# A graph layer's third source comparison, made by ScalarE in two passes of 512-column pieces

**Profiler page.** The page is one execution under the profiler, slowest core; times in us unless marked ns, Lnnn a source line. Parts: engine busy times, 40 slices in busy tenths (PEclk is TensorE's granted clock), DMA queues, the critical chain, the costliest instruction groups (busy, mean ns, idle before and its releaser), DMA issues.

```text
span 920.7 us, 52644 instructions
## 1 busy us (share of the span) xinstructions
PE 839.9 (91%) x22178; PEld 705.3 (77%) x22178; DVE 808.8 (88%) x2851; ACT 489.1 (53%) x1481; POOL 668.8 (73%) x650
## 2 busy tenths in 40 slices
PE   3988888998999998999999999999999999999955
PEld 1444677887888887888888888888888888888845
DVE  7967589999999999989899999999998989999924
ACT  2897545555555554555555555555554555555520
POOL 7277477777777777777777777777777777777760
PEclk9999989999999999999999999999999999999977
DMA  8889622322223222222322333223332333233212
GB/s 258 341 313 369 213 75 77 79 76 75 78 76 81 77 77 77 77 77 78 77 77 78 93 85 78 77 77 82 89 86 57 93 81 80 76 79 77 76 27 70
DMA packets 43766, 96.41 MB, mean 105 GB/s; under 512 B 15806, under 2 KB 15928, under 8 KB 43530
## 3 DMA queue, kind: packets, MB, share of 16 engines
q1 hardware_dynamic: 22844, 70.58, 21.7%
q0 software_dynamic: 19776, 20.29, 12.6%
q10 hardware_dynamic: 910, 2.16, 0.8%
HBM read 63.78 MB, written 29.20 MB: 101 GB/s over the span
## 4 chain that ended last, share of the span: by engine, by line
PE 67%; DVE 14%; issue 6%; DMA 5%; POOL 4%; ACT 2%; SPq 1%; DVEq 1%; POOLq 0%; ACTq 0%
PE ps L1457 24%; PE ps L1475 20%; PE ps L1499 7%; DVE u L1092 5%; PE ps L1511 4%; POOL u L594 3%; PE ps L1285 3%; PE ps L1346 2%; DMA u<-rel_dram 2%; PE ps L1375 2%; DVE u L1081 1%; PE ps L1329 1%; DVE spill_hot L944 1%; PE ps L1335 1%; DMA table<-u 1%
## 5 line engine op out<-in xcount | busy, mean ns | idle before, releaser
L594 POOL DMA_INDIRECT u<-table,row_idx x543 | 569.1, 1048 | 174.3 <-issue 163.7
L752 ACT CAST u<-ps 128x384 bf16<-128x384 f32 (+1 forms) x630 | 275.4, 479 | 292.5 <-PE ps L1457 288.2
L1457 PE MATMUL ps<-parts,u 128*128 128x192 bf16 x3430 | 321.0, 247 | 0.1
L1457 PEld LDWEIGHTS ps<-parts,u 128*128 128x128 bf16 x3430 | 275.6, 98 | 13.8 <-issue 10.7
L1475 PE MATMUL ps<-u 32*64 32x272 bf16 (+1 forms) x14560 | 266.0, 278 | 9.4 <-issue 9.0
L1092 DVE TENSOR_SCALAR u<-iota_key,z_sb 128x272 bf16<-128x272 f16 x1190 | 261.5, 288 | 13.9 <-DVE win_x L989 7.6
L1475 PEld LDWEIGHTS ps<-u 32*64 32x64 bf16 x14560 | 205.6, 105 | 49.5 <-issue 31.8
L1081 DVE TENSOR_SCALAR u<-u,node_id 128x2048 bf16<-128x2048 f16 (+1 forms) x210 | 155.7, 767 | 20.5 <-DMA u<-rel_dram 17.8
L769 ACT COPY u<-ps 128x272 f32<-128x272 f32 (+3 forms) x280 | 94.0, 422 | 66.2 <-PE ps L1475 65.5
L1499 PE MATMUL ps<-u,w_cat 128*64 128x136 f32 x1120 | 82.2, 285 | 1.7 <-ACT u L769 1.5
L1109 DVE TENSOR_TENSOR accT<-accT,u 128x17 f32 (+1 forms) x363 | 61.0, 168 | 23.2 <-ACT u L769 14.8
(11 more groups left out here) (159 smaller groups left out, 696.0 us busy)
## 6 DMA issues: line engine op xcount, KB each, us to landing
u<-rel_dram SPq DMA_DIRECT2D x70, 544.0 KB
table<-u SPq DMA_DIRECT2D x24, 1024.0 KB, 5.8
u<-table,row_idx POOLq DMA_INDIRECT x543
rel_dram<-rel_row SPq DMA_DIRECT2D x70, 4.2 KB
out<-h_sb SPq DMA_DIRECT2D x3, 224.0 KB
out<-h_sb ACTq DMA_DIRECT2D x3, 224.0 KB
u<-rows_dram,idx_h POOLq DMA_INDIRECT x40, 4.8
msg_x<-table,spill_row POOLq DMA_INDIRECT x35
```

What stands on the lines that cost most here:

```text
L594: pool.indirect_dma_start(out=msg_p[:, b, j, :], out_offset=None, in_=table, in_offset=bass.IndirectOffsetOnAxis(ap=row_idx[:, j, m:m + 1] ...
L752: act.copy(msg_s[:, u % MB, 0:width, :].rearrange("p q c -> p (q c)"), ps[gather_bank(u)][:, 0:width * ROW]).then_inc(s_gev, 1)
L1457: last = pe.matmul(there, hot[:, n % HRING, t - q * SK, q * P:(q + 1) * P], parts[:, t, :], start=t == blocks[0], stop=t == blocks[-1])
```

**Starting point.**

| | kernel before |
|---|---|
| median of three runs | 921.18 us |
| profiled execution | 922.6 us, span 920.7 us |
| granted TensorE clock, mean | 0.976 of full speed |
| TensorE matmul busy | 839.9 us (91%) |
| VectorE busy | 808.8 us (88%) |
| GpSimd busy | 668.8 us (73%) |
| ScalarE busy | 489.1 us (53%) |
| chain of waits: TensorE, VectorE, DMA, ScalarE | 67%, 14%, 5%, 2% |
| comparison passes on VectorE (L1081) | 155.7 us, 210 passes |

**Computes.**

```python
def _L0_gnn_ref(feat, weight, src, dst, etypes):
    h_src = feat[src]
    msg = jnp.zeros((h_src.shape[0], weight.shape[2]), dtype=feat.dtype)
    for r in range(num_rels):
        mask = etypes == r
        msg = msg + h_src * mask[:, None].astype(feat.dtype) @ weight[r]
    return jax.ops.segment_sum(msg, dst, num_segments=feat.shape[0])

h = jnp.maximum(_layernorm(x, axis=-1), 0.0)
x = x + _L0_gnn_ref(h, L0_gnn_weight, src, dst, edge_type_16)
```

**Modification.** The comparison k = 2 of every pair leaves VectorE. ScalarE makes it in four pieces of 512 columns, each by two passes: |bc - node| into a buffer `away`, then relu(1 - away) into `hot`. Both wait for the pass before. Pieces 0 and 1 for pair n+1 stand in ScalarE's program behind the messages of the first third of pair n and ahead of `take_sums`; pieces 2 and 3 stand behind the messages of the second third. TensorE's gather and the broadcast that reuses a `bc` buffer wait for the pieces as well. Two small constants are made by GpSimd, and some buffers are laid over each other to make room.

```diff
+    AWAY = 512
@@
+        away = sb("away", [P, AWAY], F16)
+        minus_id, one = sb("minus_id", [P, 1]), sb("one", [P, 1])
@@ def spread_rel(g)
                 if g >= BCR:
                     sp.wait_ge(s_hot, g - BCR + 1)
+                    sp.wait_ge(s_ahot, 4 * (g - BCR + 1))
@@ ScalarE
+            compared = [0]
+
+            def last_source_hots(n, parts_of):
+
+                k, there = SK - 1, (NT - SK + 1 + SK - 1) // SK * P
+                if parts_of[0] == 0:
+                    act.wait_ge(s_bc[n % BCR], 16 * (n // BCR + 1))
+                    if n == 0:
+                        act.wait_ge(s_minus, 2)
+                    if n >= HRING:
+                        act.wait_ge(s_gat, GB * (n - HRING + 1))
+                for i in parts_of:
+                    a, b = i * AWAY, min((i + 1) * AWAY, there)
+                    if compared[0]:
+                        act.wait_ge(s_ahot, compared[0])
+                    act.activation(away[:, 0:b - a], bc[:, n % BCR, a:b], ACT.Abs, bias=minus_id[:, 0:1]).then_inc(s_away, 1)
+                    compared[0] += 1
+                    act.wait_ge(s_away, compared[0])
+                    act.activation(hot[:, n % HRING, k, a:b], away[:, 0:b - a], ACT.Relu, bias=one[:, 0:1], scale=-1.0).then_inc(s_ahot, 1)
+
+            last_source_hots(0, (0, 1, 2, 3))
             for i, (n, c) in enumerate(STREAM):
                 if i and spill_placed(*STREAM[i - 1]) is not None:
                     take_spilled(spill_placed(*STREAM[i - 1]))
                 take_messages(n, c)
+                if n + 1 < NPR and c < 2:
+                    if n == 0 and c == 0:
+                        act.wait_ge(s_fl_h, 1)
+                    last_source_hots(n + 1, ((0, 1), (2, 3))[c])
                 if c == 0 and n >= 1:
                     take_sums(n - 1)
@@ VectorE, source_hots(n, k)
+                if k == SK - 1:
+                    return
@@
-                if k == SK - 1:
+                if k == SK - 2:
                     last.then_inc(s_hot, 1)
@@ TensorE, gather(n, c)
                     if q == 0:
                         pe.wait_ge(s_hot, n + 1)
+                        pe.wait_ge(s_ahot, 4 * (n + 1))
```

More of the change, by code:

```diff
@@ L276, in gnn_program @@
         min_h, max_h, base_h = sb("min_h", [HT, 1]), sb("max_h", [HT, 1]), sb("base_h", [HT, 1], I32)
-        src_h, typ_h, dst_h = (sb(n, [HT, P]) for n in ("src_h", "typ_h", "dst_h"))
+        nat_h = sb("nat_h", [P, 3 * P])
+        src_h, typ_h, dst_h = (nat_h[0:HT, i * P:(i + 1) * P] for i in range(3))
         idx_h, key_h = sb("idx_h", [P, HT], I32), sb("key_h", [P, HT])
         iota_early = sb("iota_early", [P, HKEYS], F16)
-        res_h = sb("res_h", [P, 2, HT // 2 * HW])
+        assert HT * HW <= 3 * P
+        res_h = nat_h[:, 0:HT * HW].rearrange("p (a c) -> p a c", a=2)
+        away = sb("away", [P, AWAY], F16)
+        minus_id, one = sb("minus_id", [P, 1]), sb("one", [P, 1])
         root = sb("root", [P, 1])
@@ L382, in gnn_program @@
             sem(f"s_{n}") for n in ("src_b", "typ_b", "dst_b", "nat_b", "turn_b", "turned_b", "base_b", "row_b"))
+        s_ahot, s_away, s_minus = sem("s_ahot"), sem("s_away"), sem("s_minus")
         s_done, s_oT, s_half, s_res = sem("s_done"), sem("s_oT"), sem("s_half"), sem("s_res")
@@ L551, in _ @@
             pool.wait_ge(s_const, 16)
+            pool.iota(minus_id[:, :], [[1, 1]], base=-(SK - 1) * P, channel_multiplier=-1,
+                      allow_small_or_imprecise_dtypes=True).then_inc(s_minus, 1)
+            pool.memset(one[:, :], 1.0).then_inc(s_minus, 1)
             for k in range(8):
```

**Effect.** The kernel now needs 40.8% more time.

The changed kernel takes 1303.54 us (median of 4 runs, 1296.98 to 1307.09), the kernel before 923.62 us beside it: a ratio of 1.408, 95% interval [1.404, 1.413], or 380 us more. The span of the profiled execution is 1295.2 us, the mean granted clock 0.86 of full speed (0.976 before).

The account below looks back on a forecast made before the run. TensorE bounds the kernel before, a closed one-pair loop through ScalarE and the broadcast after. Steps of 15.1 us plus 0.3 give 15.4 us a pair; (15.4 - 10.83) x 67 = 306, so 921 + 306 = 1227 us, range 1170 to 1280.

Parts of the forecast that it names:

- the way: Direction for the whole kernel: slower by over 1%, given 96%; within 1% 2%, faster by over 1% 2%.
- the loop: ScalarE's in-order queue, from one relation row's copy through its broadcast, passes and copies to the next: 15.4 us a pair.
- The loop's sum: One pair's round through ScalarE: 5.57 + 4.84 + 1.39 + 1.29 + 0.81 + 1.20 = 15.1 us, plus 0.3.
- the relation row's copy to the landed broadcast (5.57): From ScalarE's copy beginning at 503.33 to the next pair's broadcast being usable at 508.90: 5.57 us.
- passes (4.84): ScalarE's eight passes over 512 columns a pair, at 605 ns each from a copy's row: 4.84 us.
- 10.83 us from four pairs: Time of one pair before the change, (546.66 - 503.33) / 4 from the timeline: 10.83 us.
- the forecast's increase: Added time over 67 pairs, (15.4 - 10.83) x 67: 306 us on top of 921.
- the load just fit: ScalarE's 5.8 us of work plus 4.84 us of passes would by load alone just fit a 10.83 us pair.
- the 0.3 us for waits: ScalarE's waits for the last gather, begun after delayed sums, and steps between dependent passes: 0.3 us a pair.
- the clock: TensorE's clock may sink as it idles more; no size given, said to be held by the range.

**Why the forecast had the way and the loop right and the size wrong.**

**The main cause.** The change puts ScalarE's passes and its wait for the next pair's broadcast into one closed loop that goes once round a pair: ScalarE copies out a relation row, the row is written and broadcast, ScalarE (in order) waits for it, makes four passes, copies sums and messages, makes four more, copies again, and only then reaches the next relation row. In every second pair TensorE also weighs sums by relation; call the others light. In the trace of the changed kernel a round is 15.8 us in a light pair, of which 5.85 are passes and 2.7 idle time before the broadcast; on the mean of all pairs it is 16.79 us, and a pair took 11.15 us before, when TensorE set it. Neither half does it alone: the wait alone, without passes, made the kernel 46 us slower; the passes alone, without the wait, 158 us; both 380 us. In the run of the passes alone ScalarE waits for no transfer and is 83% busy, so neither the transfer nor the load is the whole cost: there TensorE stood still 169 us for copies that ScalarE made behind the passes. In the changed kernel it stands still 281 us for such copies (146 in the light pairs, 135 in the weighing ones), in the kernel before 1 us at the same places, and its matmuls are 123 us longer busy besides.

**What bounds the kernel.** The forecast named TensorE before and the loop through ScalarE after. So it came: TensorE's share of the chain of waits fell from 67% to 29%, ScalarE and DMA rose from 7% to 59%. VectorE's saved 50 us of comparisons (155.7 to 106.0) bought nothing; its idle time grew instead.

**The loop's sum.** The forecast added up one round from rows of the kernel before: 15.1 us of steps, from the relation row's copy to the landed broadcast (5.57), passes (4.84) and copies, and 0.3 for waits, 15.4 us. A light pair's round in the trace has 15.81, its steps in the same order 5.86, 5.85 and 4.10; the mean of such pairs is 15.53. That this is so near is partly luck, by errors that cancel: eight passes took 5.85 us, not the 4.84 I took from a 605 ns copy of 512 columns out of PSUM; each pass is 722 ns, and the dependent pass behind it starts 755 ns after it began. The copies around them took less of the path than their merged rows say, since neighbours overlap (sums 1.23 rather than 1.39, last messages 0.95 rather than 1.20). With pieces of 1024 columns, four passes fewer, the kernel was 69 us faster, so the passes' size counts on the path. The pair before was misread as well, and that hid as much of the miss: I took 10.83 us from four pairs, where the mean of 50 is 11.15, so the forecast's increase was 0.32 us a pair, or 21 us, too large on that side. Likewise I let the load just fit (5.8 + 4.84 us in 10.83); in the changed kernel ScalarE worked 685 of 1000 us, 11.5 us a pair, more than a pair took before.

The fixed part could have been read: the Trainium skill, "ScalarE: Activation LUTs", section "What ACT_TABLE_LOAD costs", gives about 280 ns + 0.833 ns a column for a pass whose bias is a per-partition operand; by that, an estimate, 706 ns at 512 columns and 1133 at 1024. This case's traces agree within 3% (722 and 1148 ns).

**The step that failed: the 0.3 us for waits, and the clock.** I wrote that TensorE could begin the last gather late and that the clock may sink. The first I priced at 0.3 us, together with the steps between dependent passes; the clock had no term in the sum, only a place in the range. But TensorE stood still in every pair until ScalarE had copied, 4.2 us in the light pairs and 4.0 in the weighing ones (means of 24 each), and in the work behind that the granted clock was 0.66 and 0.61 of full speed, in the one pair of each kind that I took from the trace. In a light pair ScalarE was making passes meanwhile, and the low clock cost nothing. In a weighing pair, every second one, TensorE has more to do before the last gather: the 72 matmuls of the sums and the first 16 of the weighing took 2.27 and 2.03 us, where they take 1.25 and 1.13 at full clock, and ScalarE in turn waited 2.66 us for the gather. Weighing pairs took 18.05 us, not 15.4. This was shown by adding work: with 60 matmuls a pair, whose results nothing reads, in TensorE's wait the clock went from 0.86 to 0.974, the weighing pair from 18.05 to 15.98 us and the kernel from 1303.5 to 1245.1 us. The clock alone thus carries about 58 of the 76 us between the forecast of 1227 and the 1303.5 measured; without its fall the time is inside the forecast's range of 1170 to 1280.

The Trainium skill, "TensorE: Matmul & The Clock Gate", section "What's actually happening", says that the throttled state is the default and that activity releases it. By that rule the stalls of this loop cost twice, and the traces agree: where the passes did not wait for the broadcast, TensorE stood still for 1.80 us instead of 4.45 and was granted 1.00 in the same stretch.

**The rest.** Of the 18 us that remain, about 11 lie in the first two pairs, whose broadcasts followed each other after 18.6 and 26.7 us instead of 17.9 and 16.2: there ScalarE made the eight passes of pair 0 and the eight of pair 1 with little more than two copies of messages between them, and copied the next relation row out at 126.89 us instead of 114.36. The forecast had no term for that. The other 7 are what the errors in a pair's time, up and down, leave over, and I did not take them apart. Of the 176 us that neither the wait nor the passes cost alone, the clock explains about 58 by run; that the rest is slack which each half alone still found (ScalarE worked 6.0 us of 11.15 before) fits the rows but was not run by itself.

**A theory that fell on the way.** I held the weighing pairs to be late because the sums stood behind the pieces in ScalarE's queue. With the sums copied ahead of the wait and the pieces, nothing else changed, they went only from 18.05 to 17.35 us, at an unchanged clock of 0.859; the kernel won 66 us, in the light pairs somewhat more (15.53 to 14.59). TensorE stood still in other places of that kernel, for copies behind the later pieces, and was as slow behind them.

**What to carry to other kernels.**

Before moving work to an engine that shows 47% idle time, write down where in its order the work must wait for its input, and follow the loop from its own last output back to that input: idle time in an in-order queue is usable only for work whose operands are there. Check that loop's sum against the time of a round, and not the load alone: here ScalarE's load of 11.5 us a pair was 0.3 us more than the 11.15 that a pair took before, the loop of 15.8 us 4.7 more. And where the change makes TensorE stand still for microseconds in every round, price the matmuls behind the stall at the lower clock as well, by rows at that clock.

**What the runs showed of the hardware that I had not expected.**

- Adding 4200 matmuls (246 us of busy time) to a kernel made it 58 us faster, because they stood where TensorE waited and the clock behind that stayed up (0.974 instead of 0.86 on the mean).
- A wait of 4.45 us was followed by a granted clock of 0.61 over the next 6 us, in which TensorE was busy throughout; matmuls in that stretch took up to 1.8 times as long (2.27 against 1.25 us for the same 72). A wait of 1.80 us, in the kernel whose passes waited for no broadcast, was followed by 1.00 over 5 us once, and two waits of 1.80 and 1.75 us with 3 us of work between them by 0.64 over 4.7 us.
- A ScalarE pass from SBUF with a per-partition bias costs 296 ns + 0.83 ns a column, worked out from 722 ns at 512 and 1148 at 1024; a plain copy of 512 columns from PSUM took 605 ns. Of passes of 722 ns that depend on each other, the next starts 755 ns after the one before, so nothing of the fixed part is hidden.
